# Vision-transformer block in float32: the front in rounded passes, the third scores in banks of their own, router logits as eight columns of the output projection

## What was changed

- Embedding, Q, K: operands are split into a rounded float32r part (ScalarE) and a rest (VectorE), and multiplied in passes of one record each. The position table and the token bias come in by a small input and one rounded product for each half.
- The third unit's scores go to banks 2 and 3 and wait for no softmax step; the value products have 96 columns instead of 192 (the zeros for the other head of a pair are made by ScalarE while it copies).
- The router weights, centred over the features, are appended to the residual's operand and, multiplied by the output projection on the chip, to `wout`: the logits come out of the same banks as the projection, as columns 192 to 199, and are scaled by the norm's rstd. The products of x1 with the router weights go, and so do ScalarE's plain copies of x1.
- The exponential of the logits is computed before x1 is rounded, and the gate chain runs on VectorE ahead of the first expert's splits, with `first` and `second` in place of `first` and `chosen`.
- One warm-up matmul is put behind the first and one behind the second attend.

Cut to its core:

```diff
-
-            return bank[4 + r % 4][:, 256 * (r // 4):256 * (r // 4 + 1)]
+            return bank[4 + r if r < 4 else r - 2][:, 0:256]
 
         def unit_scores(u):
-            lo = 0 if u < 2 else 256
-            return high[:, 2 * (u % 2):2 * (u % 2) + 2, lo:lo + 256] \
-                .rearrange("p r (a k) -> p r a k", k=IMGS)
...
+            for c in range(KC):
+                act.wait_ge(xw_in[c], 16)
+                nc.scalar.copy(xw_hi[:, c, EB:EB + E + TOKENS], xw_sb[:, c, :]) \
+                    .then_inc(xw_hi_ready, 1)
+            act.wait_ge(wqk_here, 16)
+            nc.scalar.copy(wqk_hi[:, :, :], wqk[:, :, :]).then_inc(wqk_hi_ready, 1)
+            act.wait_ge(ha_done, 1)
+            nc.scalar.copy(ha_hi[:, :], bank[0]).then_inc(ha_hi_ready, 1)
+            act.wait_ge(hb_done, 1)
+            nc.scalar.copy(hb[:, :], bank[1]).then_inc(hb_sum, 1)
+            act.wait_ge(ha_lo_ready, 1)
+            nc.scalar.copy(ha[:, :], bank[0]).then_inc(ha_ready, 1)
...
             def copy_v(i):
+
                 act.wait_ge(v_done, i + 1)
-                nc.scalar.copy(v_blk[:, 2 * i:2 * i + 2, :].rearrange("p a e -> p (a e)"),
-                               bank[(i + 1) % 4][:, 0:2 * E]).then_inc(v_ready, 1)
-
+                for h in range(2):
+                    nc.scalar.activation(
+                        v_blk[:, 4 * i:4 * i + 4, :]
+                        .rearrange("p a (r h d) -> p a r h d", h=2, d=HD)[:, :, :, h, :],
+                        bank[1 - i][:, 0:2 * E].rearrange("p (a r d) -> p a r d", a=4, d=HD),
+                        ACT.Identity, scale=col(C_VMASK + h)).then_inc(v_ready, 1)
+
+            exponentials(0)
             exponentials(1)
             exponentials(2)
             copy_v(0)
             copy_v(1)
-            copy_v(2)
-            copy_v(3)
...
-            nc.scalar.activation(table[:, 2:3], col(C_EPS), ACT.Gelu)
-
+            act.wait_ge(rt, 3)
+            nc.scalar.activation(lexp[:, :, :], lshift[:, :, :], ACT.Exp).then_inc(rt_exp, 1)
             act.wait_ge(x1T_done, 1)
             nc.scalar.copy(xa_hi[:, :], bank[4]).then_inc(xa_hi_ready, 1)
-            act.wait_ge(xb_hi_ready, 1)
-            nc.scalar.copy(xb[:, :], bank[5]).then_inc(x_copied, 1)
-            act.wait_ge(xlo_ready, 1)
-            nc.scalar.copy(xa[:, :], bank[4]).then_inc(x_copied, 1)
...
+            dve.wait_ge(fold_ready, 1)
+            nc.vector.tensor_copy(ident_r[:, :], ident[:, :]).then_inc(ident_r_ready, 1)
+            nc.vector.tensor_copy(fold_r[:, :], fold[:, :]).then_inc(ident_r_ready, 1)
+            for c in range(KC):
+                dve.wait_ge(xw_hi_ready, c + 1)
+                nc.vector.tensor_tensor(xw_hi[:, c, 0:EB], xw_sb[:, c, 0:EB],
+                                        xw_hi[:, c, EB:2 * EB].bitcast(F32), ALU.subtract) \
+                    .then_inc(wt_lo_ready, 1)
+                nc.vector.tensor_tensor(xw_lo[:, c, :], xw_sb[:, c, EB:EB + EA + TOKENS],
+                                        xw_hi[:, c, 2 * EB:2 * EB + EA + TOKENS].bitcast(F32),
+                                        ALU.subtract).then_inc(xw_lo_ready, 1)
+            dve.wait_ge(wr_sum_done, 1)
+            for i, rows in enumerate((slice(0, P), slice(0, EB))):
+                nc.vector.scalar_tensor_tensor(
+                    out=wrc[rows, i, :], in0=bank[7][rows, 256:256 + EXPERTS], scalar=-1.0 / E,
+                    in1=cols[rows, C_WR + EXPERTS * i:C_WR + EXPERTS * (i + 1)], op0=ALU.mult,
+                    op1=ALU.add).then_inc(wrc_ready, 1)
+            dve.wait_ge(wqk_hi_ready, 1)
+            nc.vector.tensor_tensor(wqk_lo[:, :, :], wqk[:, :, :], wqk_hi[:, :, :].bitcast(F32),
+                                    ALU.subtract).then_inc(wqk_lo_ready, 1)
+
+            dve.wait_ge(ha_hi_ready, 1)
+            nc.vector.tensor_tensor(ha_lo[:, :], bank[0], ha_hi[:, :].bitcast(F32), ALU.subtract) \
+                .then_inc(ha_lo_ready, 1)
+            dve.wait_ge(hb_sum, 1)
+            nc.vector.tensor_tensor(hb[0:EB, :], bank[1][EB:P, :], hb[0:EB, :], ALU.add) \
+                .then_inc(hb_sum, 1)
+            dve.wait_ge(hb_sum, 2)
+            nc.vector.tensor_copy(hb_r[0:EB, :], hb[0:EB, :]).then_inc(hb_hi_ready, 1)
+            dve.wait_ge(hb_hi_ready, 1)
+            nc.vector.tensor_tensor(hb_r[EB:P, :], hb[0:EB, :], hb_r[0:EB, :].bitcast(F32),
+                                    ALU.subtract).then_inc(hb_lo_ready, 1)
...
+            dve.wait_ge(wr_turned, 1)
+            dve.wait_ge(wout_here, 16)
+            for i, rows in enumerate((slice(0, P), slice(0, EB + 1))):
+                nc.vector.tensor_copy(wout[rows, i, E:EW],
+                                      bank[6][rows, 256 + EXPERTS * i:256 + EXPERTS * (i + 1)]) \
+                    .then_inc(wout_wide, 1)
...
+            dve.wait_ge(x1_act, 2)
+            rt_step(nc.vector.tensor_tensor(logit[:, :, :], low[:, :, E:EW], by_tile(rstd[:, :]),
+                                            ALU.mult))
+            rt_step(nc.vector.tensor_tensor(
+                logit[:, :, :], logit[:, :, :],
+                cols[:, C_BR:C_BR + EXPERTS].unsqueeze(1).broadcast_to([P, NT, EXPERTS]), ALU.add))
+            nc.vector.tensor_reduce(lmax[:, :], logit[:, :, :], AX, ALU.max).then_inc(lmax_ready, 1)
+            dve.wait_ge(lmax_ready, 1)
+            rt_step(nc.vector.tensor_tensor(lshift[:, :, :], logit[:, :, :], by_tile(lmax[:, :]),
+                                            ALU.subtract), wait=False)
...
+            for t in range(HT):
+                h_split(t, 0, 2 * (t + 1))
+
+
+            nc.vector.tensor_copy(acc[:, :, 0, :], x1[:, :, :]).then_inc(acc_ready, NT)
 
...
-            def embed_a(c):
-                pe.wait_ge(xw_in[c], 16)
-                return pe.matmul(bank[0], xw_sb[:, c, TOKENS:TOKENS + EA], xw_sb[:, c, 0:TOKENS],
-                                 start=(c == 0), stop=(c == KC - 1), skip_group_check=True)
-
-            def embed_b(c):
-                at = EB * (c % 2)
-                return pe.matmul(bank[1][at:at + EB, :], xw_sb[:, c, TOKENS + EA:TOKENS + E],
-                                 xw_sb[:, c, 0:TOKENS], start=(c < 2), stop=(c >= KC - 2),
-                                 skip_group_check=True)
-
-            for c in range(0, KC, 2):
-                embed_a(c)
-                mm = embed_a(c + 1)
-                if c + 2 == KC:
+            def embed_rounded(c):
+                pe.wait_ge(xw_hi_ready, c + 1)
+                x = xw_hi[:, c, EB + E:EB + E + TOKENS]
+                pe.matmul(bank[0], xw_hi[:, c, 2 * EB:2 * EB + EA], x, start=(c == 0), stop=False,
+                          skip_group_check=True)
+                pe.wait_ge(wt_lo_ready, c + 1)
+                pe.matmul(bank[1], xw_hi[:, c, 0:2 * EB], x, start=(c == 0), stop=False,
+                          skip_group_check=True)
+
+            def embed_rest(c):
+                pe.wait_ge(xw_lo_ready, c + 1)
+                rest_x = xw_lo[:, c, EA:EA + TOKENS]
+                pe.matmul(bank[0], xw_lo[:, c, 0:EA], xw_hi[:, c, EB + E:EB + E + TOKENS],
+                          start=False, stop=False, skip_group_check=True)
+                mm = pe.matmul(bank[0], xw_hi[:, c, 2 * EB:2 * EB + EA], rest_x, start=False,
+                               stop=(c == KC - 1), skip_group_check=True)
+                if c == KC - 1:
                     mm.then_inc(ha_done, 1)
-                embed_b(c)
-                mm = embed_b(c + 1)
-            mm.then_inc(hb_done, 1)
-
-            def qk(dst, part, kt):
-                return pe.matmul(dst, wqk[:, kt, P * part:P * (part + 1)], hT[:, kt, :],
-                                 start=(kt == 0), stop=(kt == 1), skip_group_check=True)
-
-            pe.wait_ge(wqk_here, 16)
+                mm = pe.matmul(bank[1], xw_hi[:, c, 0:2 * EB], rest_x, start=False,
+                               stop=(c == KC - 1), skip_group_check=True)
+                if c == KC - 1:
+                    mm.then_inc(hb_done, 1)
+
+            def positions():
+                pe.wait_ge(ident_r_ready, 2)
+                pe.wait_ge(pos_ready, 1)
+                one_hot = fold_r[0:POS_ROWS, 0:PATCHES].unsqueeze(2) \
+                    .broadcast_to([POS_ROWS, PATCHES, IMGS])
+                for part in range(2):
+                    pe.matmul(bank[part], pos_r[:, P * part:P * (part + 1)], one_hot, start=False,
+                              stop=False, skip_group_check=True)
+
+            def sum_router_weights():
+
+                pe.wait_ge(all_ones, 1)
+                pe.wait_ge(cols_here, 16)
+                sums = bank[7][:, 256:256 + EXPERTS]
+                pe.matmul(sums, ones[:, :], cols[:, C_WR:C_WR + EXPERTS], start=True, stop=False)
+                pe.matmul(sums, ones[0:EB, :], cols[0:EB, C_WR + EXPERTS:C_WR + 2 * EXPERTS],
+                          start=False, stop=True).then_inc(wr_sum_done, 1)
+
```

(218 more changed lines are left out.)

52 lines of the change are left out of this document (25 added, 27 removed).

## The program it belongs to

```python
h = patches @ W + b + pos_emb                       # 512 x 768 by 768 x 192
q, k, v = (h @ Wq.T + bq) * SCALING, h @ Wk.T + bk, h @ Wv.T + bv
attn = softmax(q @ k.T) @ v                         # 16 patches x 12 heads, 32 x 32 each
x1 = layernorm(h + attn @ Wout.T + bout)            # no scale, no shift
gates = softmax(x1 @ Wr + br)                       # 8 experts
top_g, top_i = lax.top_k(gates, 2)
for e in range(8):
    w_e = sum(top_g * (top_i == e))
    out += w_e * (gelu(x1 @ W1[e] + b1[e]) @ W2[e] + b2[e])   # 192 -> 768 -> 192
return layernorm(x1 + out)
```

## Where the time went without the edit

| | |
|---|---|
| median of 3 runs | 165.51 us (164.44 to 165.75) |
| the profiled execution, its time | 165.15 us |
| its span in the profile | 163.3 us |
| PE (TensorE matmul) busy | 154.0 us, 94% |
| PEld (weight load) busy | 123.5 us |
| DVE (VectorE) busy | 87.6 us |
| ACT (ScalarE) busy | 81.8 us |
| POOL (GpSimd) busy | 62.8 us |
| chain that ended last | PE 85%, DVE 6%, ACT 4%, issue 2% |

### One profiled run, no edit

The page is one execution under the profiler, slowest core; times in us unless marked ns, Lnnn a source line. Parts: engine busy times, 40 slices in busy tenths (PEclk is TensorE's granted clock), DMA queues, the critical chain, the costliest instruction groups (busy, mean ns, idle before and its releaser), DMA issues.

```text
span 163.3 us, 3402 instructions
## 1 busy us (share of the span) xinstructions
PE 154.0 (94%) x1332; PEld 123.5 (76%) x1332; DVE 87.6 (54%) x181; ACT 81.8 (50%) x134; POOL 62.8 (38%) x42
## 2 busy tenths in 40 slices
PE   6999999599999999999999999999999999999980
PEld 6433476497567878878987997898798799789980
DVE  1003669226635499934870683485088168248573
ACT  3000184456783969307903960970694295089120
POOL 3000014730096009795029307804910960603242
PEclk9999999999999999999999999999999999999998
DMA  4999200032000800082700360080040000000002
GB/s 153 374 411 422 106 4 0 4 112 88 0 0 14 325 4 2 8 307 51 313 0 0 81 251 9 0 304 33 0 144 0 0 0 0 0 4 2 0 24 72
DMA packets 4348, 14.79 MB, mean 91 GB/s; under 512 B 616, under 2 KB 1264, under 8 KB 4336
## 3 DMA queue, kind: packets, MB, share of 16 engines
q1 hardware_dynamic: 4192, 14.56, 24.2%
q10 hardware_dynamic: 144, 0.06, 0.2%
HBM read 14.23 MB, written 0.39 MB: 90 GB/s over the span
## 4 chain that ended last, share of the span: by engine, by line
PE 85%; DVE 6%; ACT 4%; issue 2%; POOL 0%; ACTq 0%; POOLq 0%
PE banks L892 23%; PE banks L855 19%; PE banks L863 10%; PE banks L899 10%; PE banks L699 3%; PE banks L718 3%; PE banks L753 2%; PE banks L692 2%; PE banks L704 2%; PE banks L788 1%; PE banks L738 1%; PE banks L838 1%; PE banks L812 1%; PE banks L925 1%; ACT q_b L355 1%
## 5 line engine op out<-in xcount | busy, mean ns | idle before, releaser
L892 PE MATMUL banks<-w_s,h_hi 128*128 128x384 f32 x192 | 56.9, 364 | 0.4 <-DVE acc L624 0.3
L293 POOL TENSOR_TENSOR w_lo<-raw,w_hi 128x768 fp32r<-128x768 f32 x16 | 31.7, 2001 | 53.8 <-DVE w_hi L438 41.3
L561 DVE TENSOR_TENSOR h_lo<-banks,h_hi 128x512 fp32r<-128x512 f32 x48 | 32.6, 687 | 36.2 <-ACT banks L408 36.2
L406 ACT ACTIVATE h_hi<-banks,cols 128x512 fp32r<-128x512 f32 x48 | 34.3, 714 | 28.9 <-PE banks L863 28.8
L899 PE MATMUL banks<-w_s,h_lo 128*128 128x192 f32 x192 | 43.8, 255 | 0.0
L892 PEld LDWEIGHTS banks<-w_s,h_hi 128*128 128x128 f32 x192 | 34.5, 189 | 3.7 <-issue 2.2
L899 PEld LDWEIGHTS banks<-w_s,h_lo 128*128 128x128 f32 x192 | 36.1, 190 | 0.0
L408 ACT ACTIVATE banks<-banks,cols 128x512 f32<-128x512 f32 x48 | 33.1, 690 | 0.0
L299 POOL TENSOR_TENSOR w_s<-raw,w_s 128x1152 fp32r<-128x1152 f32 x8 | 21.3, 2666 | 6.6 <-DVE w_s L442 6.6
L624 DVE SCALAR_TENSOR_TENSOR acc<-banks,gate,acc 128x384 f32<-128x384 f32 x28 | 17.2, 614 | 4.9 <-PE banks L892 4.8
L855 PE MATMUL banks<-xa_hi,w_hi 128*128 128x512 f32 x48 | 19.5, 406 | 0.2 <-ACT xa_hi L393 0.2
(11 more groups left out here) (114 smaller groups left out, 158.4 us busy)
## 6 DMA issues: line engine op xcount, KB each, us to landing
raw<-in_w_dram SPq DMA_DIRECT2D x8, 768.0 KB, 5.8
raw<-in_w_dram SPq DMA_DIRECT2D x8, 576.0 KB, 3.8
xw_sb<-in_xw_dram SPq DMA_DIRECT2D x6, 352.0 KB, 4.9
wqk<-in_wqk_dram SPq DMA_DIRECT2D x1, 384.0 KB, 6.8
wv<-in_wv_dram SPq DMA_DIRECT2D x1, 384.0 KB, 7.3
out_dram<-y_out SPq DMA_DIRECT2D x4, 96.0 KB, 1.6
wout<-in_wout_dram SPq DMA_DIRECT2D x1, 192.0 KB, 8.8
cols<-in_cols_dram ACTq DMA_DIRECT2D x1, 63.0 KB, 3.7
```

Of the source, the lines that this page charges most:

```text
L293: nc.gpsimd.tensor_tensor(w1_lo[slot][:, part], raw1[slot][:, part], w1_hi[slot][:, part].bitcast(F32), ALU.subtract) \
L406: nc.scalar.activation(h_hi[par][:, tile, :], src, ACT.Gelu, bias=bias) \
L561: nc.vector.tensor_tensor(h_lo[par][:, t, :], bank[t], h_hi[par][:, t, :].bitcast(F32), ALU.subtract) \
L892: return pe.matmul(b[:, 0:2 * E], h_hi[par][:, t, tok], w2_s[par][:, t, :, :].rearrange("p a e -> p (a e)"), start=start, stop=stop, skip_ ...
```

## Forecast, written ahead of the run

TensorE was taken to set the end. Terms -3.1 + 0.7 + 0.6 - 2.5 = -4.3 us, with 0.2 us from the first expert step, took 165.5 to 161.0 us, range 158.0 to 163.6.

## On the chip

Slower: a run takes 2.6% more time than it did.

The changed kernel took 169.77 us, median of 4 runs (168.91 to 172.69), against 165.33 us of the kernel before (164.44 to 165.75). The ratio is 1.026, with a 95% interval of 1.021 to 1.031: slower, where 161.0 us was forecast. The profiled execution took 169.23 us, its span is 167.4 us, 4.1 us more than before, and the mean granted clock of TensorE is 0.958 instead of 0.996. PE busy is about the same (154.8 us), DVE busy rose from 87.6 to 102.1 us. Some executions of every kernel are slower, over 1.5% above its fastest: medians are over all executions, ratios leave the slower ones out, and the traces of the first and of the last experiment are of slower ones.

A forecast was written before the change was run, and what follows sets the result against it.

The forecast's parts named there:

- at most 0.2 was forecast: Expert loop: 0.2 us from the first expert step, taken off beside the -4.3 us sum.
- TensorE sets the end, and what the front saves arrives almost whole: Expert loop: TensorE busy 74.93 of 75.00 us, so front savings should reach the end almost whole.
- The gate chain moves ahead of the hidden splits, where I see slack: First expert, VectorE: gate chain moves ahead of the hidden splits into supposed slack; no size given.
- The logits' pairs leave TensorE, -2.5: Behind the norm: the logits' eight pairs at 0.32 us leave TensorE, -2.5 us.
- Value products 2.7 us less, attends end 3.1 us earlier: Attention: no bank wait for third scores, value columns halved, about 2.7 us less; last attend ends near 31.7, not 34.8 us.
- First scores 1.2 us later: Before attention: splitting ha and hb before Q and K and turning router weights delay first scores about 1.2 us.
- The saving of 1.7 us that I worked out for the passes and did not count: Embedding: five rounded passes per chunk make 1.17 us, 1.7 us less over six chunks; stage given no gain.
- Table load, +0.6: Behind the norm: the exponential's 1.28 us table load stands before x1's rounding; partly hidden, +0.6 us.
- The hole may stay, +0.7: Attention: the unexplained 1.43 us hole inside the second attend may stay, +0.7 us.
- The strongest way to the other side, 167 us: VectorE's splits run behind TensorE, residuals and table load fully exposed, new holes: 167 us; chance of slower 0.05.
- the 0.4 of the forecast: Attention: residuals grow by eight-column products, near 0.4 us per tile, partly where TensorE would idle.

The follow-up runs named there:

- traces of the first: Changed kernel with VectorE's gate chain put back behind the first expert's six splits, all else kept: 163.87 us, ratio 0.984 to the kernel before.
- the last experiment: Changed kernel with gate chain behind the splits and six wide products between scores, plus one wide product behind each residual: 164.68 us, ratio 0.988.

## Review

### Why the prediction was wrong

Forecast were 4.5 us less than before; the span grew by 4.1. By stages, the first up projection began 3.3 us later and not 1.8 us earlier (5.1 us off), the first expert took 2.4 us more and not 2.5 less (4.9 us off), and behind it 1.6 us came back, of which at most 0.2 was forecast.

The main cause of the slower time is the place of the gate chain on VectorE (the small instructions that turn the router's logits into gates). The change put it ahead of the first expert's six splits of h, the hidden activations, where GpSimd is splitting weights. Three instructions of 128x32 and 128x8 elements, which read two tensors in SBUF, then took 1.72, 1.74 and 2.68 us instead of 0.2, each until one of GpSimd's instructions ended. The chain ended 5.5 us late, TensorE stood idle 3.24 us for the splits, and the eighteen main passes of the second up projection behind that wait ran mostly at 1.2 GHz, 6.00 us instead of 4.4: 4.9 us together. With the chain alone put back behind the splits, the kernel took 163.87 us instead of 169.77, a ratio to the kernel before of 0.984 instead of 1.026; with the order kept and only GpSimd's splits held back until the gates were done, 163.48 us and 0.984 as well. Each is enough to turn the slower kernel into one that is no slower than before, within the intervals (0.967 to 1.001 and 0.965 to 1.004).

The Trainium skill, "SBUF — State Buffer", section "Who interferes with whom", says that a VectorE instruction with two SBUF inputs contends with a GpSimd instruction that reads SBUF, for a port that is held for the whole instruction. The traces agree: held were those with two inputs in SBUF, and the split of x1 or h, which takes one input from PSUM, took its 0.69 us beside a busy GpSimd in the kernels with the chain put back.

Point by point:

- "TensorE sets the end, and what the front saves arrives almost whole": borne out, in that a later front and a wait in the first expert reached the end almost whole; the fault lay in what was to be saved.
- "The gate chain moves ahead of the hidden splits, where I see slack": this is the step that failed. It entered the sum as nothing, without a number for the chain or for the slack. In the kernel before, the chain ran from 57.1 to 60.4 us while GpSimd was idle; moved, it stood beside GpSimd's splits and took 8.6 us (47.67 to 56.27), and the move cost the 4.9 us above. The kernel before had shown the effect in small: its subtraction of the maxima, 128x32, took 0.41 us instead of 0.19 and ended at 51.5 us with a GpSimd instruction.

```profile
48.85 2.63 POOL L299 TENSOR_TENSOR w_s<-raw,w_s 128x1152 fp32r<-128x1152 f32 x1
51.13 0.41 DVE L575 TENSOR_TENSOR lshift<-logit,lmax 128x32 f32<-128x32 f32 x1
```

- "The logits' pairs leave TensorE, -2.5": right. With the chain put back, the first expert takes 14.57 us instead of 17.10 before, 2.53 less.
- "Value products 2.7 us less, attends end 3.1 us earlier": this is the second step that failed. At full clock the work shrank nearly as said (3.12 us of values, where 4.04 us for three quarters make 5.4 at the old width), but the sum took the full clock for granted. It was at its lower level for 6.8 us in the last scores and the values and for 3.4 us in the attends, which by the durations of the same groups at full clock in the other traces cost about 4 us (0.6 in the scores, 2.1 in the values, 1.3 in the attends and the warm-ups behind them; an estimate). The attends ended 3.2 us later than before, not 3.1 earlier. With wide products between the scores the values were back at 3.12 us and the ratio was 1.008 instead of 1.026. Also, one quarter of the values had filled a stretch in which the third scores could not start in the kernel before, so only the 4.04 us lay on the chain.
- "First scores 1.2 us later": 2.2 us. About 1.1 came from the embedding, which I gave no loss (it ended at 14.7 instead of 13.6 us). The chain of waits starts there with the input's transfer: ScalarE stood idle 1.03 us until the third chunk landed at 6.95 us, and TensorE behind it (before, TensorE reached that chunk at 7.7 us and found it there). Three 64-column subtractions were also held to 0.63, 0.41 and 0.76 us instead of 0.22 while GpSimd prepared the positions; only the first of them kept TensorE waiting, 0.17 us. No run separates the two. The other 1.15 us is the splitting of ha and hb (the two parts of the embedded tokens) ahead of Q and K. The saving of 1.7 us that I worked out for the passes and did not count is 1.6 by its own numbers.
- "Table load, +0.6": nothing. The exponential was done at 44.45 us, before x1 was turned.
- "The hole may stay, +0.7": it came, 1.32 us, now in the scores; what it is stays open.
- "The strongest way to the other side, 167 us": the side was right, its causes were not. The table load cost nothing, the residuals grew by about 0.3 us a tile, less than the 0.4 of the forecast, and of VectorE's new splits those ahead of the first scores cost 1.15 us. The gate chain and the clock are not in it.

The clock in the attention stage is the second cause, shown in less detail. In the changed kernel it fell during the 1.3 us hole, in the two traces with only the gate chain or only GpSimd's splits moved some 1.5 to 1.8 us behind a like hole; with the first half of the values between the scores it fell with no hole ahead, in an unbroken run of narrow products (32 or 128 rows, with 32 or 96 columns moving); with wide products between them it held in two traces and fell in a third. So the fall does not need idleness; that narrow work brings it is not shown, for the kernel before went through narrow attends with a hole of 1.43 us at 1.00. What decides it is open. The Trainium skill, "TensorE: Matmul & The Clock Gate", section "Part 1: The HAM clock gate", gives the two levels and says that the array's recent activity sets them; the traces agree on the levels, and show that a PE row of "busy 1.00" need not keep the upper one. The kernel before has one wide product of the projections (1.07 us) between its first two units of scores, and held 1.00 there in its trace.

With the gate chain put back and wide products between the scores the kernel took 162.64 us, and 161.74 in the execution that held the full clock (162.94 in one with a mean of 0.997). That is near the 161.0 of the forecast, but partly by luck. In its trace the attends ended at 36.0 us, 3.6 later than the 32.4 that the forecast gives with its hole; 1.8 us of this are the six added products. About half was made up by the table load that cost nothing (0.6) and by the 1.5 us that came back behind the first expert, of which at most 0.2 was forecast.

### What to carry to other kernels

Before a chain of small VectorE instructions is moved into "free" time, look at what GpSimd does in that stretch: here an instruction with two SBUF inputs cost what was left of GpSimd's instruction, however small it was itself. Where the order must stay, let GpSimd wait instead; here one wait brought as much as undoing the move, within the intervals. And a sum over a stage of many small matmuls needs the granted clock as a term of its own: here halving the columns of the value products saved almost nothing where the clock halved too.

### What the runs showed of the hardware that was not expected

- A VectorE instruction of 128x8 elements took 2.68 us behind one GpSimd instruction of 128x1152; the wait is counted as busy time of VectorE. With the two held before it, it makes 5.5 of the 14.5 us by which that busy time rose, from 87.6 to 102.1 us.
- The clock of TensorE fell to 1.2 GHz near 22 us while its row showed no idle time since 20 us, in the kernel with values between the scores.
- Runs of narrow products open holes that no semaphore explains: 1.32 us behind 141 records of scores, 0.38 us in the values with six wide products in the scores, 0.92 us in the attends with four more of them; the kernel before had 1.43 us in an attend. The profile's instruction queue moves one piece of 0.02 MB some 1 to 2 us ahead of each of these (near 21.5 us for the hole at 22.65, near 36.5 for the one at 38.0), but also where no hole follows. Whether they are waits for instructions was not tested.
